# Edge convolution: first-layer outputs share one PSUM bank, the freed bank holds attributes and two products, and the dot product is one reduction

## The diff under test

The two 128x256 outputs of the first layer now lie in the two halves of one PSUM bank, and TensorE writes one after ScalarE's Silu of the step before. The bank that this leaves holds three things that lay in SBUF: the attributes `y` of eight steps (copied there by one `tensor_copy` in every eighth step), and the products `wy` and `we`. The vector product `vy` reads its attributes from there. The dot product over three components, two additions before, is one `tensor_reduce`.

```diff
-        we = sb("c_we", [P, QT, 2 * MUL])
-        wy = sb("c_wy", [P, QT, MUL])
-        ps_h = [pb(f"c_ps_h{i}", [P, 512]) for i in range(2)]
+        ps_h = pb("c_ps_h", [P, 2, 2 * P])
+        ps_v = pb("c_ps_v", [P, 512])
...
-                nc.scalar.activation(hid[:, u % 2, :], ps_h[u % 2][:, 0:2 * P], ACT.Silu,
+                nc.scalar.activation(hid[:, u % 2, :], ps_h[:, u % 2, :], ACT.Silu,
...
-            STEPS = 8
+            STEPS = 7
+            y_of = ps_v[:, 0:U * QT * 4].rearrange("p (t k) -> p t k", k=4)
+            wy = ps_v[:, 128:256].rearrange("p (t c) -> p t c", c=MUL)
+            we = ps_v[:, 256:512].rearrange("p (t c) -> p t c", c=2 * MUL)
...
+                y3_v = y_of[:, QT * u:QT * u + QT, 1:4].unsqueeze(3).broadcast_to([P, QT, 3, MUL])
...
+                if u == 0:
+                    if not early(i, u, 1):
+                        v.wait_ge(msg_ok, j)
+                    v.tensor_copy(y_of, g.y[:, bass.ds(j * QT, U * QT), :]).then_inc(y_ok, 1)
+                    v.wait_ge(y_ok, i + 1)
...
-                n_vy = sig(v.tensor_tensor(vy[:, :, :].rearrange("p k (m c) -> p k m c", m=3), x[:, :, 1:4, :], y3,
-                                           ALU.mult))
+                n_vy = sig(v.tensor_tensor(vy[:, :, :].rearrange("p k (m c) -> p k m c", m=3), x[:, :, 1:4, :],
+                                           y3_v, ALU.mult))
...
-                n_d = sig(v.tensor_tensor(dot[:, :, :], vy[:, :, 0:MUL], vy[:, :, MUL:2 * MUL], ALU.add))
+                n_d = sig(v.tensor_reduce(dot[:, :, :], vy[:, :, :].rearrange("p k (m c) -> p k c m", m=3), AX.X,
+                                          ALU.add))
...
-                after(n_d)
-                n_d2 = sig(v.tensor_tensor(dot[:, :, :], dot[:, :, :], vy[:, :, 2 * MUL:3 * MUL], ALU.add))
...
-                if not early(i, u, 2):
-                    pe.wait_ge(silu_ok, i * U + (u - 1))
+                if not early(i, u, 1):
+                    pe.wait_ge(silu_ok, i * U + u)
...
-                nc.tensor.matmul(ps_h[u % 2][:, 0:2 * P], g.w_hidden[q:q + 16, :], attr[q:q + 16, u // 4, :],
+                nc.tensor.matmul(ps_h[:, u % 2, :], g.w_hidden[q:q + 16, :], attr[q:q + 16, u // 4, :],
```

More of the change, by code:

```diff
@@ L527, in edge_convolution @@
         zeroed = sem("c_zeroed")
+        y_ok = sem("c_y_ok")
         msg_ok = sem("c_msg_ok")
@@ L716, in step @@
                 add(3)
-                after(n_d2)
+                after(n_d)
                 n_m3 = sig(v.tensor_tensor(o[:, :, MUL:2 * MUL], w[:, :, 3, :], dot[:, :, :], ALU.mult))
```

## The computation

```python
h = silu(edge_scalar_attr @ Wfc1 * (1.0 / np.sqrt(NSC)))
w = (h @ Wfc2 * (1.0 / np.sqrt(HID))).reshape(-1, 4, MUL)      # MUL = 32
es = xs1[edge_src]                                             # (E, 32)
ev = xv1[edge_src]                                             # (E, 32, 3)
ys = edge_attr[:, 0]
yv = edge_attr[:, 1:4]
m0 = w[:, 0] * es * ys[:, None]
m3 = w[:, 3] * einsum('eui,ei->eu', ev, yv) * INV_SQRT3
m1 = w[:, 1][:, :, None] * es[:, :, None] * yv[:, None, :]
m2 = w[:, 2][:, :, None] * ev * ys[:, None, None]
mid = segment_sum(concatenate([m0, m3, m1, m2], axis=1), edge_dst, num_segments=n)
```

## Baseline

| what | value |
|---|---|
| time, median of 3 runs | 5107.56 us (5103.58 to 5111.97) |
| the profiled execution's own time | 5113.55 us |
| its span in the profile | 5111.8 us |
| VectorE (DVE) busy | 3895.3 us, 76% of the span |
| TensorE (PE) busy | 3718.6 us, 73% |
| GpSimd (POOL) busy | 3573.4 us, 70% |
| ScalarE (ACT) busy | 2523.2 us, 49% |
| stretch from 800 to 1200 us, in the convolution: DVE / POOL busy | 337.53 / 306.71 us of 400 |

### One profiled run, no edit

One profiled execution on the slowest core, in us unless ns is written; L12 is line 12 of the kernel. 1 busy time (PEld: TensorE's weight loads), 2 busy tenths in 40 slices (PEclk: granted clock), 3 DMA queues, 4 the chain that ended last, 5 costly groups with the idle time before them and its releaser, 6 DMA issues. The chain is left out here.

```text
span 5111.8 us, 105381 instructions
## 1 busy us (share of the span) xinstructions
PE 3718.6 (73%) x17661; PEld 2884.9 (56%) x17661; DVE 3895.3 (76%) x10456; ACT 2523.2 (49%) x6113; POOL 3573.4 (70%) x3821
## 2 busy tenths in 40 slices
PE   5777777777778777767666667666767776663887
PEld 4555555555555555545555566556656665562665
DVE  4888888888888888876577777777777777773886
ACT  4444444444444444435455555555555555541776
POOL 3777777777777777751377777777777777762666
PEclk8889898888888888889888888898888888875999
DMA  6665555555555555555577777787777877772221
GB/s 198 198 194 174 152 157 152 153 155 157 152 151 152 153 155 153 154 155 186 177 226 231 224 227 228 225 230 222 229 229 222 231 223 227 231 208 68 68 78 46
DMA packets 1040006, 914.04 MB, mean 179 GB/s; under 512 B 147571, under 2 KB 956199, under 8 KB 1039951
## 3 DMA queue, kind: packets, MB, share of 16 engines
q0 software_dynamic: 134992, 334.41, 24.1%
q10 hardware_dynamic: 439632, 340.91, 20.3%
q1 hardware_dynamic: 465327, 238.13, 16.4%
HBM read 516.21 MB, written 396.77 MB: 179 GB/s over the span
## 5 line engine op out<-in xcount | busy, mean ns | idle before, releaser
L612 POOL DMA_INDIRECT c_x<-table_f,c_idx x1664 | 1664.4, 1000 | 558.4 <-issue 507.0
L1188 POOL DMA_INDIRECT e_qv<-table_qv,e_idx x1664 | 1574.6, 946 | 525.9 <-issue 473.8
L771 PE MATMUL c_ps_s<-c_msg,c_hot 128*128 128x256 f32 x3328 | 1009.3, 456 | 477.5 <-DVEq L721 438.0
L771 PEld LDWEIGHTS c_ps_s<-c_msg,c_hot 128*128 128x128 f32 x3328 | 701.3, 221 | 743.4 <-DVE c_out L731 587.5
L1384 PE MATMUL e_ps_o<-e_rhs,e_hot 128*128 128x144 f32 x3328 | 639.7, 330 | 423.9 <-DVE e_out L1272 267.9
L1272 DVE SCALAR_TENSOR_TENSOR e_out<-e_out,same_block,e_ps_o 128x144 f32<-128x144 f32 x1664 | 604.7, 363 | 354.3 <-DMA table_sums<-e_out 165.2
L1384 PEld LDWEIGHTS e_ps_o<-e_rhs,e_hot 128*128 128x128 f32 x3328 | 507.7, 213 | 547.3 <-DVE e_out L1272 479.3
L731 DVE SCALAR_TENSOR_TENSOR c_out<-c_out,same_block,c_ps_s 128x256 f32<-128x256 f32 x1664 | 787.7, 473 | 9.3 <-DMA table_sums<-c_out 8.7
L624 ACT ACTIVATE c_hid<-c_ps_h 128x256 f32<-128x256 f32 x416 | 159.8, 384 | 1187.8 <-PE c_ps_h L751 1138.9
L1201 ACT ACTIVATE e_apart<-column,rel 128x128 f32<-128x128 f32 x1664 | 531.4, 390 | 96.9 <-issue 53.3
L1365 PE MATMUL e_ps_k<-e_keys,e_hot_t 128*128 128x128 f32 x3328 | 547.9, 319 | 1.9 <-DMA e_keys<-table_k 1.9
(11 more groups left out here) (239 smaller groups left out, 4855.9 us busy)
## 6 DMA issues: line engine op xcount, KB each, us to landing
table_sums<-c_out ACTq DMA_DIRECT2D x416, 512.0 KB
table_sums<-e_out ACTq DMA_DIRECT2D x416, 288.0 KB
e_keys<-table_k SPq DMA_DIRECT2D x1664, 64.0 KB
c_attr<-in_attr SPq DMA_DIRECT2D x1664, 4.0 KB
c_x<-table_f,c_idx POOLq DMA_INDIRECT x1664
e_qv<-table_qv,e_idx POOLq DMA_INDIRECT x1664
table_resets<-reset SPq DMA_DIRECT2D x8, 1664.0 KB, 7.7
e_reset<-table_resets SPq DMA_DIRECT2D x104, 128.0 KB
```

The source lines that it names most:

```text
L612: gp.indirect_dma_start(x_src[:, u % 4, k, :], None, g.f0, bass.IndirectOffsetOnAxis(ap=idx[:, h, c:c + 1], axis=0)).then_inc(gathered[u % ...
L771: last = nc.tensor.matmul(ps_s[u % 2][k // 2][:, W0 * (k % 2):W0 * (k % 2) + W0], hot[:, u % 2, k, :], msg[:, u % 2, k, :], start=True, st ...
L1188: gp.indirect_dma_start(qv[:, h, c, :], None, g.qv, bass.IndirectOffsetOnAxis(ap=idx[:, h, c:c + 1], axis=0)).then_inc(gathered[h][q], 16)
```

## Measured

Faster: a run takes 1.6% less time than it did.

The changed kernel takes 5024.27 us (median of 4 runs, 5020.27 to 5028.39) beside 5105.57 us for the kernel before (median of 4, 5100.48 to 5111.97). The ratio is 0.9836, with a 95% interval of 0.9824 to 0.9849: 77 to 90 us less. The profiled execution took 5021.57 us, its span is 5019.9 us, 91.9 us less than the span before.

A forecast was written before the change was run, and what follows sets the result against it. The prediction took GpSimd's gathers to bound the convolution: 1664 gathers times 54 ns saved, 90 us, off 5107.6 us gives 5018 us, with VectorE's changes and the stricter wait adding nothing; range 4992 to 5062 us.

The forecast's parts named there:

- The main cause: Convolution gathers on GpSimd: without VectorE operations of two SBUF sources they fall from 1000 to about 946 ns, 90 us less.
- GpSimd sets the pace: Convolution: GpSimd's gathers of 1000 ns with some 305 ns of issue between them bound it, 5.22 us for four.
- the attention's 946 ns: Average length of the attention's gathers beside other VectorE work, taken as the level the convolution's gathers would fall to.
- How long a held gather waits: One gather at 1203.72 took 1.25 us, read as standing still until the vector product ended, about 0.44 us less 0.13 us.
- VectorE's own time hardly moves: VectorE in the convolution: PSUM source as fast, 281 against 285 ns; reduction equal to the two additions' 570 ns.
- The copy of attributes: VectorE, once in eight steps: copy with its wait about 0.5 us each, 26 us in all, within VectorE's idle time.
- The way to the other side: PSUM-written products and strided reduction lengthen VectorE's step by over 0.9 us, ending near 5150 us; chance of slower 0.05.
- The stricter wait for the first layer: TensorE, first layer: costs nothing, since TensorE has already waited for the same Silu in the second layer ahead.

## Looking back

### Why the prediction was right, and which of its terms were off

**The main cause.** The forecast was 5018 us, in a range of 4992 to 5062, from one cause: gathers that no longer stand still under VectorE operations with two SBUF sources. Measured were 5024.27 us, and the cause holds. With the attributes and both products put back into SBUF, and nothing else changed, the kernel took 5075.67 us (0.9928 of the kernel before, where the changed kernel takes 0.9836), and its gathers went from 944 back to 979 ns. With `we` alone, one of the two products, put back it took 5043.10 us, and only gathers that started under the two message operations that read it, m0 and m1, were long. An added product of two SBUF sources lengthened the gathers that started under it, by 11.2 us in sum, and the same product with one PSUM source lengthened none.

**GpSimd sets the pace.** Right: its four gathers and the gaps between them made the step (four times 944 and about 305 ns is 5.00 us, a step of the changed kernel takes 4.99 us), and the time followed the gathers' sum. From the kernel before to the changed one, GpSimd's busy time in gathers fell by 94.2 us and the span by 91.9 us. The medians differ by 81.3 us, as the profiled run before the change, 5113.55 us, lay 8 us above its median. The forecast of 90 us took the attention's 946 ns as what a gather takes undisturbed; it was 944.

**How long a held gather waits.** Right: the prediction read from one gather that it waits, from 0.13 us after its start, until the operation ends. In the trace before the change, from 400 to 2150 us, such an operation had begun before 432 gathers and still ran 0.13 us after their start; 407 of them took, within 30 ns, what the operation then still had to run, on top of 944 ns. All of the excess, 80.5 us, was with gathers that started under the six operations of two SBUF sources: the vector product, the two additions, m0, m1 and m2.

**What the prediction left out.** Which operations do the harm depends on phase, the point of VectorE's work at which a gather starts, and the reduction shifts it. Replacing the two additions by one reduction in the kernel before, and nothing else, gave 5082.03 us beside 5112.83 us, 31 us less, although attributes and products stayed in SBUF: m1 then met 24 gathers at their start instead of 162, and in those 24 it began 16 to 35 ns after the gather and held none. Yet taking the reduction out of the changed kernel gave 5027.11 us, no difference that can be measured. The two parts don't add up, since both remove the same waits; with the sources in PSUM, phase is of no account.

**"VectorE's own time hardly moves."** That reading from PSUM costs nothing held: the vector product took 554 ns where it had taken 561, m1 549 where it had taken 553. The other terms were too small, though together they did not make VectorE set the pace. The reduction took 588 ns where 570 were put for the two additions; products written to PSUM took 426 and 291 ns, 8 to 10 ns more than when written to SBUF. The products' own writing to PSUM was not in the sum. The copy of attributes cost 295 ns and about 0.75 us of idle time ahead of it, some 1.0 us where 0.5 us was put, and the wait for its end comes on top. VectorE's wait for gathers, 295.1 us before in the whole convolution, shrank to 35.8 us in 321 of its 416 steps. The lines of m1 and `we` before the change, 500 to 2100 us:

```profile
L707 DVE TENSOR_TENSOR c_msg<-c_we,y 128x384 f32<-128x384 f32 x306 | 169.2, 553 | 0.0
...
L699 DVE TENSOR_TENSOR c_we<-c_ps_w,c_x 128x256 f32<-128x256 f32 x305 | 127.4, 418 | 0.0
```

**The way to the other side** was said to need a VectorE step longer by over 0.9 us. No row gives that margin, and it was far too wide. Before the change VectorE waited for gathers 295.1 us in 416 steps, 0.71 us a step; in the changed kernel it is 0.11 us. Some 0.25 us of the difference went with the shorter step; the rest went into the longer operations, the copy and VectorE's other waits. One more operation of 0.41 us a step, with a PSUM source and with all gathers at 943 ns, brought the step from 4.99 to 5.19 us and the time to 5117.02 us, no better than before the change (5112.83 us beside it). My own expectation for that run, 5020 to 5040 us, fell by the same mistake: it compared busy time with the step and left out that VectorE also waits about 0.24 us ahead of each vector product for its own last operation, and about a microsecond at each copy.

**The stricter wait for the first layer** was said to cost nothing. No run isolates it. The kernel before with the reduction alone came to 0.9935 of its time; with the shared bank, the stricter wait and the copy as well, attributes and products still in SBUF, it came to 0.9928. So the three together cost nothing measurable there, while gathers set the pace.

**The granted clock** of TensorE rose with the change, from 0.868 to 0.889 over the span, but it isn't the cause: the changed kernel with attributes and products put back into SBUF had 0.882 and took 5075.67 us, with the two additions put back it had 0.883 and took 5027.11 us.

On such conflicts the Trainium skill, page "SBUF — State Buffer", section "Who interferes with whom", says that a VectorE instruction with two SBUF inputs contends with a GpSimd instruction that reads SBUF, that one with at most one SBUF input (outside of certain modes) doesn't, and that `tensor_reduce` on this chip never does. The gather reads its indices, `c_idx`, from SBUF. By that rule only the gathers under the six old operations should have been long, and this trace agrees: 80.5 us of excess with them before, none under the reduction (147 gathers in the changed kernel, together 0.5 us less than 944 ns each).

### What to carry to other kernels

Where gathers issued by GpSimd set the pace, look at the spread of their lengths, not the mean alone, and at which VectorE operation had begun before a long one and was still under way. Moving one source of such an operation to PSUM takes the wait away at 8 to 10 ns for each product that is written there; reordering VectorE's work can take part of it away too, but then hangs on phase. Before counting on the gain, work out how much idle time the next engine has left in the shorter step, its own waits taken off: here VectorE's wait for gathers was down to 0.11 us a step.

### What the runs showed of the hardware that wasn't expected

- Which one starts first decides, within some tens of ns. In the trace before the change the first gather below started 0.02 us ahead of m1 and took 0.95 us; the second started 0.15 us behind m2, also of two SBUF sources, and took 1.22 us:

```profile
1199.70 0.95 POOL L612 DMA_INDIRECT c_x<-table_f,c_idx  x1 [0.31 <-issue]
1199.72 0.57 DVE L707 TENSOR_TENSOR c_msg<-c_we,y 128x384 f32<-128x384 f32 x1
...
1200.80 0.55 DVE L713 TENSOR_TENSOR c_msg<-c_wy,c_x 128x384 f32<-128x384 f32 x1
1200.95 1.22 POOL L612 DMA_INDIRECT c_x<-table_f,c_idx  x1 [0.30 <-issue]
```

  From 400 to 2150 us such an operation began within the first 0.13 us of 193 gathers and had not begun before them; none of these took over 5 ns more than 944 ns.
- The waiting goes both ways, but VectorE's is short. Before the change 71 operations of two SBUF sources took 10 to 72 ns longer than their median. All began between 43 ns before and 27 ns after a gather's recorded start, and none of these gathers was long. A vector product that is 0.56 us elsewhere:

```profile
1619.49 0.63 DVE L694 TENSOR_TENSOR c_vy<-c_x,y 128x384 f32<-128x384 f32 x1 [0.49 <-DMA c_x<-table_f,c_idx]
1619.53 0.94 POOL L612 DMA_INDIRECT c_x<-table_f,c_idx  x1 [0.30 <-issue]
```

  In the changed kernel, where it reads one source from PSUM, it took 553 to 556 ns in all 416 records. The Trainium skill, page "SBUF — State Buffer", section "🔬 SBUF: two separate sides", describes an exclusive lock on which whichever starts first keeps the other out for the whole instruction. The trace agrees where VectorE is first: the gather waits for the operation's end. It differs where the gather is first: no such operation was held for more than 72 ns of a gather's 944 ns, and the measurement decides.
- The copy of 128x128 attributes took 295 ns into PSUM, and 228 ns into SBUF where attributes and products were put back there.
